# Softplus of a selective-scan kernel as one ScalarE function, 5 of 16 B products on GpSimd, and its stages placed anew

## The edit

The softplus stages (`dt_out0`, `dt_out1`, `soft_exp`, `soft_ln`, `soft_lin`, `soft_relu` on ScalarE, `soft_gap`, `soft_sum`, `dt_sum` on GpSimd, `first_softplus` on VectorE) become one stage `soft` on ScalarE: a table load, two Softplus reads of PSUM, and a table load back. GpSimd makes `dbu` for states 0, 3, 6, 8 and 12. The table `AT` is written anew; at mod 16 the silu and tanh visit stands in step 2 behind the second `da`, the softplus visit in step 7 behind the first, `bn_attn` in step 7, `log_var`, `rstd` and `shift` in step 9, and `x1_scale` in step 11.

```diff
-POOL_STATES = (0, 4, 7)
+POOL_STATES = (0, 3, 6, 8, 12)
...
-    "x_load": (-64, 0), "bc_store": (-13, 0), "out_store": (66, 0),
-
-    "soft_gap": (-10, 0), "soft_sum": (-9, 0), "dt_sum": (-6, 0), "dtu": (-5, 0), "x1_add": (30, 0), "out_add": (65, 0),
...
-    "z_out1": (-17, 0), "silu": (-16, 1), "low": (-14, 0), "dt_out0": (-13, 0), "dt_out1": (-12, 0),
-    "soft_exp": (-12, 1), "soft_ln": (-11, 0), "soft_lin": (-11, 1), "soft_relu": (-7, 1), "dtu_copy": (-2, 1),
-    "x1_scale": (28, 1), "f_scale": (43, 1), "ft": (45, 1), "key_out": (47, 0), "key_sq": (47, 1),
-    "tanh": (48, 1), "o_scale": (62, 1),
...
+    "x_load": (-64, 0), "bc_store": (-11, 0), "out_store": (72, 0),
+
+    "dtu": (-6, 0), "x1_add": (30, 0), "out_add": (71, 0),
+
+    "hn": (-26, 0), "ht": (-22, 0), "conv_out0": (-19, 0), "conv_out1": (-17, 0), "z_out0": (-16, 0),
+    "z_out1": (-15, 0), "silu": (-14, 1), "low": (-12, 0), "soft": (-9, 0), "dtu_copy": (-2, 1),
+    "x1_scale": (27, 0), "f_scale": (44, 1), "ft": (47, 1), "key_out": (49, 0), "key_sq": (49, 1),
+    "tanh": (50, 1), "o_scale": (69, 0),
+
+    "bn_front": (-46, 1), "bn_mid": (34, 1), "gate_y": (18, 2), "take_o": (52, 0), "bn_out": (52, 2),
+    "take_v": (21, 2), "bn_attn": (23, 1),
...
-POINT_AT = {"log_var": (-41, 0), "rstd": (-41, 1), "shift": (-41, 0)}
+POINT_AT = {"log_var": (-39, 0), "rstd": (-39, 1), "shift": (-39, 0)}
...
+                u = unit_at("soft", t, slot)
+                if u is not None:
+                    if u > 0:
+                        nc.scalar.preload_act_table_set(SOFTPLUS_SET)
+                    wait(act, dtu_made, u - 1)
+                    for half in range(HALVES):
+                        evacuate(f"dt{half}", u, dt[:, u % 2, half], ACT.Softplus, bias=dt_bias[:, half:half + 1])
+                    nc.scalar.preload_act_table_set(EXP_LN_SET)
```

More of the change, by code:

```diff
@@ L12 @@
 SILU_TANH_SET = "silu_and_others"
+SOFTPLUS_SET = "softplus"
 P = 128
@@ L43 @@
 AT = {
-    "x_load": (-64, 0), "bc_store": (-13, 0), "out_store": (66, 0),
-    "soft_gap": (-10, 0), "soft_sum": (-9, 0), "dt_sum": (-6, 0), "dtu": (-5, 0), "x1_add": (30, 0), "out_add": (65, 0),
-    "hn": (-26, 0), "ht": (-24, 0), "conv_out0": (-21, 0), "conv_out1": (-19, 0), "z_out0": (-18, 0),
-    "z_out1": (-17, 0), "silu": (-16, 1), "low": (-14, 0), "dt_out0": (-13, 0), "dt_out1": (-12, 0),
-    "soft_exp": (-12, 1), "soft_ln": (-11, 0), "soft_lin": (-11, 1), "soft_relu": (-7, 1), "dtu_copy": (-2, 1),
@@ L60 @@
-    "gate": (47, 1),
+    "x_load": (-64, 0), "bc_store": (-11, 0), "out_store": (72, 0),
[5 more added lines that the diff above has]
+    "bn_front": (-46, 1), "bn_mid": (34, 1), "gate_y": (18, 2), "take_o": (52, 0), "bn_out": (52, 2),
@@ L61 @@
+    "take_v": (21, 2), "bn_attn": (23, 1),
+    "value": (51, 0), "xproj": (-13, 1), "outproj": (20, 0), "dt0": (-11, 0), "dt1": (-10, 0), "front_tr": (-23, 0),
+    "conv0": (-21, 0), "conv1": (-19, 0), "back_tr": (46, 1), "key": (48, 0), "z0": (-17, 1), "z1": (-16, 1),
+    "gate": (49, 1),
 }
-POINT_AT = {"log_var": (-41, 0), "rstd": (-41, 1), "shift": (-41, 0)}
+POINT_AT = {"log_var": (-39, 0), "rstd": (-39, 1), "shift": (-39, 0)}
 MOVED = {
-    ("hn", 1): (-22, 0), ("front_tr", 1): (-17, 0), ("ht", 1): (-16, 0), ("conv0", 1): (-12, 0), ("conv1", 1): (-10, 0),
+    ("front_tr", 0): (-25, 0), ("ht", 0): (-24, 0), ("conv0", 0): (-23, 0), ("conv1", 0): (-21, 0),
+    ("conv_out0", 0): (-21, 0), ("conv_out1", 0): (-19, 0), ("z0", 0): (-19, 1), ("z1", 0): (-18, 1),
+    ("xproj", 0): (-15, 1), ("low", 0): (-14, 0), ("bc_store", 0): (-13, 0), ("dt0", 0): (-14, 1), ("dt1", 0): (-13, 0),
+    ("soft", 0): (-12, 1), ("bn_front", 0): (-48, 2), ("dtu_copy", 0): (1, 0),
+    ("bn_front", 1): (-32, 2), ("log_var", 1): (-23, 0), ("rstd", 1): (-23, 1), ("hn", 1): (-22, 0),
+    ("front_tr", 1): (-17, 0), ("ht", 1): (-16, 0), ("conv0", 1): (-12, 0), ("conv1", 1): (-10, 0),
@@ L67 @@
     ("z0", 1): (-8, 1), ("z1", 1): (-7, 1), ("conv_out0", 1): (-10, 0), ("conv_out1", 1): (0, 1), ("z_out0", 1): (1, 0),
     ("z_out1", 1): (1, 0), ("silu", 1): (1, 1), ("xproj", 1): (2, 1), ("low", 1): (3, 0), ("bc_store", 1): (4, 0),
-    ("dt0", 1): (3, 1), ("dt1", 1): (4, 0), ("dt_out0", 1): (4, 0), ("dt_out1", 1): (5, 0), ("soft_exp", 1): (5, 1),
-    ("soft_ln", 1): (6, 0), ("soft_lin", 1): (6, 1), ("soft_gap", 1): (7, 0), ("soft_sum", 1): (8, 0),
-    ("soft_relu", 1): (10, 1), ("dt_sum", 1): (11, 0), ("dtu", 1): (12, 0), ("dtu_copy", 0): (1, 0),
@@ L72 @@
-    ("log_var", 1): (-23, 0), ("rstd", 1): (-23, 1),
+    ("dt0", 1): (3, 1), ("dt1", 1): (4, 0), ("soft", 1): (5, 0),
 }
-FIRST_SILU, FIRST_SOFTPLUS = (-19, 1), -5
+FIRST_SILU, FIRST_DTU = (-19, 1), -5
 FRONT_WEIGHTS, REST_WEIGHTS, TURN_REST, FIRST_Z_OUT = -46, -30, -24, -18
@@ L102, in pool_makes_at @@
 def pool_makes_at(t):
-    return [made for made in (t + POOL_AHEAD, t + POOL_AHEAD - 1)
-            if 0 <= made < STEPS and by_pool(made) and (made == S) == (made != t + POOL_AHEAD)]
+    made = t + POOL_AHEAD
+    return [made] if 0 <= made < STEPS and by_pool(made) else []
 def by_pool(t):
@@ L175, in mamba_sandwich @@
         low = sb("low", [P, L])
-        soft_e = sb("soft_e", [P, HALVES, L])
-        soft_w = sb("soft_w", [P, HALVES, L])
-        soft_l = sb("soft_l", [P, HALVES, L])
         dt = sb("dt", [P, 2, HALVES, L])
@@ L221, in mamba_sandwich @@
         hn_made, silu_made = sem("hn_made"), sem("silu_made")
-        abs_made, e_made, lw_made = sem("abs_made"), sem("e_made"), sem("lw_made")
-        sum_made, gap_made, gap_cut, dt_made = sem("sum_made"), sem("gap_made"), sem("gap_cut"), sem("dt_made")
         dtu_made, dtu_copied = sem("dtu_made"), sem("dtu_copied")
-        first_silu, first_ln, first_soft = sem("first_silu"), sem("first_ln"), sem("first_soft")
+        first_silu = sem("first_silu")
         da_made, dbu_dve, dbu_pool = sem("da_made"), sem("dbu_dve"), sem("dbu_pool")
@@ L236, in bc_ready, with dt_ready @@
             engine.wait_ge(bc_in[g % BC_RING], 16 * (g // BC_RING + 1))
+        def dt_ready(engine, u):
+            for half in range(HALVES):
+                engine.wait_ge(drained[bank_of(f"dt{half}", u)], count_of(f"dt{half}", u))
         def b_row(t):
@@ L321, in _ @@
                     shift_of(p)
[L322 to L336, removed]
                 u = unit_at("dtu", t)
                 if u is not None and u > 0:
-                    pool.wait_ge(dt_made, u + 1)
+                    dt_ready(pool, u)
                     pool.wait_ge(silu_made, u + 1)
                     wait(pool, dtu_copied, u)
+                    wait(pool, dbu_pool, pool_made(S * u - 1))
                     nc.gpsimd.tensor_tensor(dtu[:], dt[:, u % 2], xz[:, u % XZ_RING, 0],
@@ L413, in side_work @@
                     evacuate("xproj", u, low[:], ACT.Identity)
[L414 to L424, removed]
-                if u is not None:
[L426 to L440, removed]
+                u = unit_at("soft", t, slot)
+                if u is not None:
+                    if u > 0:
+                        nc.scalar.preload_act_table_set(SOFTPLUS_SET)
+                    wait(act, dtu_made, u - 1)
+                    for half in range(HALVES):
+                        evacuate(f"dt{half}", u, dt[:, u % 2, half], ACT.Softplus, bias=dt_bias[:, half:half + 1])
+                    nc.scalar.preload_act_table_set(EXP_LN_SET)
                 u = unit_at("hn", t, slot)
@@ L459, in side_work @@
                     rstd(p)
[L460 to L463, removed]
                 u = unit_at("dtu_copy", t, slot)
@@ L511, in side_work @@
                     nc.scalar.activation(xz[:, 0, 0], xz[:, 0, 0], ACT.Silu).then_inc(silu_made, 1)
-                    nc.scalar.preload_act_table_set(EXP_LN_SET)
+                    nc.scalar.preload_act_table_set(SOFTPLUS_SET)
                 for half in range(HALVES):
@@ L548, in _ @@
                         if s == 0 and half == 0:
-                            act.wait_ge(dt_made, u + 1)
+                            dt_ready(act, u)
                         if t == 0 and half == 0:
@@ L610, in rest_weights, with first_dtu @@
                 nc.vector.tensor_scalar(mix_wT[:, 2], mix_wT[:, 2], 0.5, None, ALU.mult).then_inc(mix_made, 1)
[L612 to L621, removed]
-                nc.vector.scalar_tensor_tensor(out=dt[:, 0], in0=soft_l[:], scalar=0.0, in1=dt[:, 0],
-                                               op0=ALU.min, op1=ALU.add).then_inc(dt_made, 1)
-                dve.wait_ge(dt_made, 1)
+            def first_dtu():
+                dt_ready(dve, 0)
                 dve.wait_ge(silu_made, 1)
@@ L695, in _ @@
                         nc.vector.tensor_copy(xz[:, 0, 1, half], misc[b][:]).then_inc(drained[b], 1)
-                if t == FIRST_SOFTPLUS:
-                    first_softplus()
+                if t == FIRST_DTU:
+                    first_dtu()
                 side_work(t, 0)
```

## What the kernel has to compute

```python
xin, z = split(x @ in_proj_w.T)                        # 256 channels each
xc = silu(causal_depthwise_conv(xin, conv_w, conv_b))
dt, Bm, Cm = split(xc @ x_proj_w.T, [8, 8 + 16])
dt = softplus(dt @ dt_proj_w.T + dt_proj_b)            # 512 x 256
A = -exp(A_log)                                        # 256 x 16 states
dA = exp(dt[..., None] * A)
dBu = (dt * xc)[..., None] * Bm[:, :, None, :]
h[l] = dA[l] * h[l - 1] + dBu[l]                       # scan along 512 positions
y = einsum('blds,bls->bld', h, Cm) + xc * D
y = (y * silu(z)) @ out_proj_w.T
# then x = x + layernorm(...), and r * (relu(k)**2 @ W_v) with r a sigmoid, norms and residual
```

## Where the time went without the edit

| | before |
|---|---|
| time, median of 3 | 1012.65 us (1010.03 to 1012.96) |
| profiled execution, its own time | 1012.78 us |
| its span in the trace | 1011.0 us |
| VectorE busy | 916.7 us (91%) |
| GpSimd busy | 888.6 us (88%) |
| TensorE matmul busy | 849.2 us (84%) |
| ScalarE busy | 752.5 us (74%) |
| mean granted TensorE clock | 0.957 of full speed |

### Profiler output for the unedited kernel

The page is one execution under the profiler, slowest core; times in us unless marked ns, Lnnn a source line. Parts: engine busy times, 40 slices in busy tenths (PEclk is TensorE's granted clock), DMA queues, the critical chain, the costliest instruction groups (busy, mean ns, idle before and its releaser), DMA issues. The chain is left out here.

```text
span 1011.0 us, 9248 instructions
## 1 busy us (share of the span) xinstructions
PE 849.2 (84%) x2387; PEld 396.8 (39%) x2387; DVE 916.7 (91%) x984; ACT 752.5 (74%) x1252; POOL 888.6 (88%) x423
## 2 busy tenths in 40 slices
PE   6587788889989898998989898998989899787673
PEld 3233333344444444344434434443434444333242
DVE  4689999999999999999999999999999999999931
ACT  4775867777978878787877878797787878674646
POOL 0379899999999999999999999999999999999731
PEclk9889999999999999999999999999999999989887
DMA  2534444444443545444454544535353545445200
GB/s 68 180 129 147 162 159 162 145 147 158 153 162 124 190 150 164 143 160 148 149 182 140 171 144 140 175 136 179 125 180 126 162 141 159 146 142 173 70 11 31
DMA packets 55894, 144.91 MB, mean 143 GB/s; under 512 B 5114, under 2 KB 22562, under 8 KB 55842
## 3 DMA queue, kind: packets, MB, share of 16 engines
q1 hardware_dynamic: 54466, 144.30, 43.4%
q10 hardware_dynamic: 1376, 0.03, 0.1%
HBM read 139.08 MB, written 5.24 MB: 143 GB/s over the span
## 5 line engine op out<-in xcount | busy, mean ns | idle before, releaser
L311 POOL TENSOR_TENSOR prod<-h,bc 128x1024 f32<-128x1024 f32 x256 | 601.8, 2368 | 50.3 <-DVE h L709 50.2
L709 DVE TENSOR_TENSOR_SCAN h<-da,dbu 128x512 f32<-128x512 f32 x512 | 597.6, 1208 | 28.1 <-ACT da L554 28.1
L762 PE MATMUL y_acc<-prod,ident 128*128 128x512 f32 x1024 | 498.8, 620 | 36.2 <-POOL prod L311 36.1
L554 ACT ACTIVATE da<-dt,neg_a 128x512 f32<-128x512 f32 x512 | 350.2, 686 | 216.1 <-DVE h L709 214.7
L762 PEld LDWEIGHTS y_acc<-prod,ident 128*128 128x128 f32 x1024 | 195.8, 200 | 275.7 <-issue 194.0
L637 DVE TENSOR_TENSOR dbu<-dtu_ps,bc 128x1024 f32<-128x1024 f32 x205 | 246.4, 1202 | 2.2 <-issue 2.2
L820 PE MATMUL misc<-hT,tap_wT 128*128 128x512 f32 (+3 forms) x256 | 124.2, 603 | 3.8 <-ACT hT L376 3.3
L317 POOL TENSOR_TENSOR dbu<-dtu,bc 128x1024 f32<-128x1024 f32 x47 | 112.5, 2393 | 0.0
L820 PEld LDWEIGHTS misc<-hT,tap_wT 128*128 128x128 f32 x256 | 47.9, 192 | 69.8 <-issue 54.3
L303 POOL TENSOR_TENSOR shift<-neg_mean,r 128x16 f32<-128x16 f32 x22 | 5.8, 262 | 57.4 <-ACT r L397 57.4
L758 PE MATMUL y_acc<-xz,diag_d 128*128 128x512 f32 x64 | 32.4, 630 | 23.5 <-DVE yg L648 23.5
(11 more groups left out here) (102 smaller groups left out, 864.9 us busy)
## 6 DMA issues: line engine op xcount, KB each, us to landing
bc<-bc_scratch SPq DMA_DIRECT2D x128, 1024.0 KB, 5.4
xr<-in_L_attn_x SPq DMA_DIRECT2D x16, 256.0 KB, 3.3
out<-o SPq DMA_DIRECT2D x16, 256.0 KB, 5.1
bc_scratch<-low SPq DMA_DIRECT2D x16, 64.0 KB, 5.0
h<-in_L_attn_in_proj_w SPq DMA_DIRECT2D x1, 256.0 KB, 3.7
h<-in_L_attn_out_proj_w SPq DMA_DIRECT2D x1, 128.0 KB
h<-in_L_ffn_W_r SPq DMA_DIRECT2D x1, 64.0 KB
h<-in_L_ffn_W_k SPq DMA_DIRECT2D x1, 64.0 KB
```

Source lines behind the costliest of these rows:

```text
L311: nc.gpsimd.tensor_tensor(prod[:, t % PROD_RING], h[:, t % H_RING], c_row(t), ALU.mult).then_inc(prod_made, 1)
L554: nc.scalar.activation(da[:, half], dt[:, u % 2, half], ACT.Exp, scale=neg_a[:, half, s:s + 1]).then_inc(da_made, 1)
L709: nc.vector.tensor_tensor_scan(h[:, t % H_RING, half], da[:, half], dbu[:, t % DBU_RING, half], 0.0, ALU.mult, ALU.add).then_inc(scanned, 1)
L762: last = nc.tensor.matmul(y_acc[:, half], ident[:], prod[:, t % PROD_RING, half], start=False, stop=(s == S - 1))
```

## Timing with the edit

New time over old: 1.0291, so slower.

The changed kernel takes 1041.99 us (median of 4 executions, 1040.51 to 1042.74) beside 1012.81 us for the kernel before (the three executions of the page before and a fourth): a ratio of 1.0291, 95% interval 1.0268 to 1.0314. It is slower by 29.2 us.

A forecast was written before the change was run, and what follows sets the result against it. VectorE and GpSimd were taken to bound the steady state together. Less work of 2.2 to 2.3 us a batch, about 1 us visit idle and up to 0.8 us back: net 1.8 us, 28 us over 16 batches; 985 us, range 970 to 1003.

The forecast's parts named there:

- Less work on both limits: Per batch, GpSimd loses one net pass, some 2.3 us, and VectorE loses two `dbu` products, 2.2 us; both limits fall together.
- Idle of VectorE behind ScalarE: Before `da`: the new softplus visit adds about 1 us idle a batch; against it, removed ScalarE stages give up to 0.8 us.
- older gaps: `o_scale` and nine ScalarE softplus passes no longer press on `da`, worth up to 0.8 us a batch.
- The visit itself: The softplus visit keeps ScalarE from `da` for about 3.8 us, leaving VectorE about 1 us idle a batch.
- The other side: ScalarE's `x1_scale` waits for GpSimd's `shift` and the visit costs double: 3 us a batch lost, about 1022 us; slower overall 0.07.
- No gain at the start: First softplus has four VectorE passes less, but loads of B and C land only about then: nothing counted.

## Looking back

### Why the prediction was wrong

The forecast was 985 us, 28 us faster; the kernel became 29.2 us slower. The main cause is one stage's new place: TensorE's `xproj` (the product of `xc` with `x_proj_w`) was put behind the first products of the batch into `y_acc`, which wait until VectorE has read the batch before out of it (`yg`). ScalarE's `low`, which copies the result of `xproj` and stands in front of the next `da`, then waits for `xproj` (50.7 us over 14 batches, none before), and VectorE's scans wait for `da` (39.5 us). With `xproj` put one step earlier alone the kernel took 1000.8 us, 41.2 us less and 1.2% faster than the kernel before.

- **Less work on both limits, 2.2 to 2.3 us a batch: right.** A steady batch of VectorE without its idle fell from 56.2 us (57.99 less 1.80 of gaps) to 54.0 us (60.79 less 6.75). In a kernel with `xproj` one step earlier and `x1_scale` three slots later, putting the two products of a batch back on VectorE cost 31.9 us.
- **Idle of VectorE behind ScalarE, net 0.2 to 0.4 us a batch: this step failed.** The prediction counted 1 us for the new visit and took off up to 0.8 us of older gaps (that leaves 0.2; its sum of 1.8 us a batch leaves 0.4). It put the wait of `low` at nothing, without a reason. Measured, VectorE's idle between the first and last scan rose from 33.7 to 97.1 us, which outweighs the 37.7 us of work saved: 25.7 us more in that stretch. The prediction looked at how long ScalarE is busy in the new table and not at what each stage in its new place would wait for; the places of `xproj`, the first `y_acc` products, `low` and `yg` can all be read from the table and the loops of the kernel after.
- **The visit itself, 1 us: mis-sized.** The gap behind it is 1.33 us, by the mechanism that it named (ScalarE away for 3.87 us; 3.8 was said). But with its two table loads left out the changed kernel took 1014.5 us, 27.5 us less; and with them left out of the kernel that had `xproj` and `x1_scale` moved, the time fell by 31.1 us, about 2 us a batch over 15 visits: beside the gap behind it, the visit makes gaps elsewhere.
- **The other side, `x1_scale` waiting for `shift` (the layer norm's offset, made by GpSimd): named, but held unlikely.** It did wait, 34.7 us in all, and the visit did cost twice the estimate. With `x1_scale` three slots later alone the kernel took 1024.8 us, 17.2 us less. The prediction's 1022 us for that side holds no wait of `low`, and how it follows from 3 us lost a batch is not written out.
- **No gain at the start: nearly right.** The first scan starts 2.6 us earlier. The stretch behind the last scan grew by 6.4 us, which the prediction did not count. In both traces ScalarE waits there in turn for TensorE, VectorE and GpSimd; after the change ScalarE scales the previous batch's `o` directly ahead of the next logarithms (1016.00 and 1017.56 us, 1031.46 and 1033.01 us), where before it did so while it would have waited for TensorE (995.18 us, logarithms at 1003.70 us). No run tested this by itself, so the cause of these 6.4 us is open.

With `xproj` and `x1_scale` both moved and all else kept the kernel took 988.8 us, close to the forecast of 985. So those two waits are nearly the whole miss. That it came so close is in part luck, for two errors offset each other: in that kernel the loads of the visit brought 28.1 us of idle (1 us a batch was counted), and without them VectorE's idle between the first and last scan was 15.0 us, 18.7 us below that of the kernel before (up to 0.8 us a batch was counted). Why ScalarE still waits for convolutions and z products in that kernel, and how much of the visit's 31 us a better place for it would save, was not tried.

The Trainium skill ("PSUM — Partial Sum Buffer", section "Engine vs sequencer instructions") calls the queues of ScalarE, VectorE and GpSimd strict first in, first out, and has matmuls start in program order. The trace agrees: `da` stood behind `low`, which waited 4.36 us, while VectorE was idle 3.48 us for that `da`; `xproj` had its input and stood 7 us behind products that waited for another engine.

### What to carry to other kernels

When stages are placed anew, list for each one what stands ahead of it in its own queue and what that waits for, not only when its own input is ready; a stage without any wait of its own is held up by a neighbour that has one. Where an engine feeds the limiting one with a buffer of one step, as ScalarE feeds VectorE here, a wait at the head of its queue comes out as idle of the limit as soon as it exceeds what the limit still has to do: 4.36 us of wait gave 3.48 us of idle, 2.31 us gave 1.94. A second table visit can pay (988.8 us with it, once two stages were moved, against 1012.8 before), but price it by a run without its loads: its own gap was 1.33 us a batch, and its loads cost about 2.

### What the runs showed of the hardware

- A Softplus read of PSUM takes 684 ns on average, where the Relu read of the same tile took 678 ns before, and Softplus starts 1.29 us after the start of its table load, with no pause between. The Trainium skill ("ScalarE: Activation LUTs", section "What ACT_TABLE_LOAD costs") gives 1283 ns for the load, which the trace shows to the nanosecond, and a drain of about 1380 ns beside it for each switch; an estimate by that page is 5.3 us for two switches, where the whole visit, two reads included, is 3.87 us here, so the drain does not show.
- TensorE's granted clock fell to 0.50 (1.2 GHz) in the middle of a steady kernel after an idle of 2.33 us in one batch, and stayed at 1.00 after 2.58 us in another. In a third batch it fell after 2.58 us as well (0.80 in the stretch of 584 to 588 us, four products 2.76 us), so the length of the idle alone does not decide. In the batches compared, the fall made the gap of VectorE 1.7 us longer. With `xproj` put one step earlier TensorE did not stand idle ahead of these products in steady batches, and they took 1.88 us for four in 12 of 16 batches.
